# Reordering the head of a message-passing kernel: x's columns loaded in parts, sums cleared in parts, radial steps ahead of the loop

### Which function is being tuned?

```python
x_j = x[src]; v_j = x_j[:, :384].reshape(E, 128, 3)
s_j = silu(x_j[:, 384:] @ W1 + b1) @ W3 + b3
r = edge_weight[:, None]
rbf = sqrt(2.0 / R_CUT) * sin(n * pi * r / R_CUT) / r            # n = 1..20
cutoff = 0.5 * (cos(pi * r / R_CUT) + 1.0) * (r < R_CUT)
s1, s2, s3 = thirds of s_j * (rbf * cutoff @ W2 + b2)
v_msg = v_j * s1[:, :, None] + s3[:, :, None] * edge_attr[:, None, :]
x = x + segment_sum(concat(v_msg, s2), dst)
# update by node (U, V, norm, silu MLP with Wu1, Wu2), then
x = x + segment_sum(update[src], dst)
out = layernorm(x_in + x)
```

### What was edited?

- The vector columns of x are loaded by three transfers with a semaphore each (blocks 0 to 3, 4 to 7, 8), and the last, partial block by one on SyncE's queue. `table_vec` waits only for the part that it reads.
- `dst` and `src` are loaded and converted each under a semaphore of its own, ahead of the edge attributes. The transposes of `dst`, `src` and the attributes are separated; the attributes' now come after the last filter.
- The clearing of `sum_rows` is issued in three thirds, the second after the store of table block 4, the third after the last filter.
- `angles`, `near` and `remainder` of the first radial piece move ahead of the first table, `scaled`, `less_high` and `low_part` in between the tables. The cutoff's scaling moves to ScalarE, and one comparison to an earlier place.
- The first two stack rounds on TensorE and ScalarE move ahead of the loop's entry. The five clears of the counts on ScalarE move from in between the tables to behind these rounds.
- Some constants are set on VectorE instead of GpSimd; several copies and memsets of the base nodes' path are dropped (the reductions read PSUM directly).

```diff
+    CUT_SCALE = 0.5 * float(np.sqrt(np.float32(2.0 / R_CUT)))
+    FEATURES = ((0, 4), (4, 8), (8, NFULL))
...
+            def load_tail(lo, hi, done):
+                sp.dma_start(x_in[0:NTAIL, NFULL, lo:hi], x[NFULL * P:N, lo:hi]).then_inc(done, 16)
+
+            def clear_sums(k):
+
+                blocks = sum_rows.rearrange("(p b r) c -> p b (r c)", p=P, b=ZB)[:, k * ZB // 3:(k + 1) * ZB // 3, :]
+                sp.dma_start(blocks, zeros_bf[:, :].bitcast(F32).unsqueeze(1).to_broadcast((P, ZB // 3, 256))
+                             ).then_inc(S["sums_zeroed"], 16)
+
             sp.dma_start(bias_f[:, 0:C3], on_rows(b3, 3)).then_inc(S["ld_b3"], 16)
             sp.wait_ge(S["edge_pads"], 1)
             load_rows(r_r, ew, 1, S["ld_r"])
+            sp.wait_ge(S["x_pads"], 1)
+            load_tail(C3, D, S["ld_s"])
+            for n, (a, b_, done) in enumerate(((dst_i, dst, "ld_dst"), (dst_hi_i, dst, "ld_dst"), (src_i, src, "ld_src"))):
+                sp.wait_ge(S["edge_pads"], n + 2)
+                load_rows(a, b_, 1, S[done])
+            load_tail(0, C3, ld_v[2])
+            sp.dma_start(bias_f[:, C3:2 * C3], on_rows(bu2, 3)).then_inc(S["ld_w2"], 16)
+            sp.wait_ge(ld_v[1], 16)
...
             sp.wait_ge(S["dve_const"], 2)
-            sp.dma_start(sum_rows.rearrange("(p b r) c -> p b (r c)", p=P, b=ZB),
-                         zeros_bf[:, :].bitcast(F32).unsqueeze(1).to_broadcast((P, ZB, 256))).then_inc(S["sums_zeroed"], 16)
+            clear_sums(0)
+            sp.dma_start(wu1[:, :, :], Wu1.rearrange("(k p) f -> p k f", p=P)).then_inc(S["ld_weights"], 16)
+            sp.dma_start(bu1c[:, :], bu1.rearrange("(p a) -> p a", a=1)).then_inc(S["ld_weights"], 16)
+            sp.wait_ge(table_stored[4], 16)
+            clear_sums(1)
+            sp.wait_ge(S["filter_made"], NW)
+            sp.dma_start(wu2[:, :], Wu2).then_inc(S["ld_weights"], 16)
+            clear_sums(2)
             at_reg = sp.alloc_register("first_node")
             sp.wait_ge(S["tables_made"], 5)
-            sp.wait_ge(S["sums_zeroed"], 16)
+            sp.wait_ge(S["sums_zeroed"], 48)
...
+            then(g.iota(harmonic_i, pattern=[[1, N_RBF]], base=1, channel_multiplier=0))
+            then(g.tensor_copy(harmonic[:, :], harmonic_i))
+            g.tensor_scalar(harmonic[:, :], harmonic[:, :], 1.0 / (2 * R_CUT), None, ALU.mult).then_inc(S["harmonic_set"], 1)
...
+            def load_x(from_, to, lo, hi, done):
+                a.dma_start(x_in[:, from_:to, lo:hi], x[from_ * P:to * P, lo:hi].rearrange("(w p) f -> p w f", p=P)
+                            ).then_inc(done, 16)
+
+            load_x(0, NFULL, C3, D, S["ld_s"])
             for to, from_ in ((w1[:, :], W1), (b1c[:, :], b1.rearrange("(p a) -> p a", a=1)), (w3[:, :], W3)):
                 a.dma_start(to, from_).then_inc(S["ld_table_weights"], 16)
-            load_x(0, C3, S["ld_v"])
+            for done, (from_, to) in zip(ld_v, FEATURES):
+                load_x(from_, to, 0, C3, done)
...
             def zero_counts(k):
                 act.wait_ge(S["edges_turned"], 5)
                 act.wait_ge(S["span_made"], 2)
+                act.wait_ge(L["wave_made"], 1)
...
+            act.wait_ge(S["cos_in"], 1)
+            act.wait_ge(S["half_pi_set"], 6)
+            a.activation(cut_c, cut_c, ACT.Sin, bias=half_pi[:, :], scale=-float(np.pi / R_CUT)).then_inc(S["cos_done"], 1)
             take_filter(0)
-            act.wait_ge(S["cos_in"], 1)
-            act.wait_ge(S["half_pi_set"], 1)
-            a.activation(cut_c, cut_c, ACT.Sin, bias=half_pi[:, :], scale=-float(np.pi / R_CUT)).then_inc(S["cos_done"], 1)
-            act.wait_ge(S["ld_edges"], 16 * 6)
-            a.copy(src_f, src_i).then_inc(S["edges_float"], 1)
-            a.copy(dst_f, dst_i).then_inc(S["edges_float"], 1)
-            for w in range(1, 3):
+            act.wait_ge(S["cos_done"], 1)
+            a.activation(cut_c, cut_c, ACT.Identity, bias=half_c[:, :], scale=CUT_SCALE).then_inc(S["cut_scaled"], 1)
+            act.wait_ge(S["ld_src"], 32)
+            a.copy(src_f, src_i).then_inc(S["src_float"], 1)
+            take_filter(1)
+            store_table(0)
+            sine(0)
+            for w in range(2, 5):
                 take_filter(w)
                 store_table(w - 1)
+            copy_wave(0)
+            for w in range(5, NW):
+                take_filter(w)
+                store_table(w - 1)
+            store_table(NW - 1)
             for c in range(3):
                 take_attr(c)
-            for w in range(3, NW):
-                take_filter(w)
-                store_table(w - 1)
-                if 4 <= w < 4 + spans:
-                    zero_counts(w - 4)
-            store_table(NW - 1)
-            sine(0)
-            copy_wave(0)
+            act.wait_ge(S["uv_turned"], 1)
+            a.copy(uT, bank[7][:, 0:C]).then_inc(S["uv_taken"], 1)
             for b in range(WORK_TABLES, TABLES):
                 act.wait_ge(table_stored[b], 16 * through(NW, b, TABLES))
-
-            act.wait_ge(S["half_pi_set"], 5)
-            act.wait_ge(S["pool_const"], 12)
+            for q in range(2):
+                take_stack(q)
+            act.wait_ge(S["uv_made"], 1)
+            a.copy(u_uv[:, 1, :], bank[5][:, 0:C]).then_inc(S["uv_set"], 1)
+            for span in range(spans):
+                zero_counts(span)
...
+                c = min(w // 4, 2)
+                dve.wait_ge(ld_v[c], 16 if c < 2 else 32)
...
+            dve.wait_ge(S["harmonic_set"], 1)
+            angles(0)
+            near(0)
+            remainder(0)
+            dve.wait_ge(S["ld_dst"], 64)
+            v.tensor_copy(dst_f, dst_i).then_inc(S["dst_float"], 1)
+            v.tensor_copy(dst_hi_f, dst_hi_i).then_inc(S["dst_float"], 1)
+            table_vec(0)
+            dve.wait_ge(S["dst_float"], 2)
             v.tensor_reduce(most[:, :], dst_f.rearrange("g (j f) -> g j f", j=TJ), AX.X, ALU.max).then_inc(S["span_made"], 1)
             v.tensor_reduce(least[:, :], dst_hi_f.rearrange("g (j f) -> g j f", j=TJ), AX.X, ALU.min).then_inc(S["span_made"], 1)
-            table_vec(0)
+            table_vec(1)
+            dve.wait_ge(S["cut_scaled"], 1)
+            then(v.tensor_tensor(coef_c[:, :], cut_c, coef_c[:, :], ALU.mult))
+            scaled(0)
+            table_vec(2)
+            dve.wait_ge(S["edges_turned"], 1)
+            v.tensor_copy(columns(dst_c[:, :]), turned(0)).then_inc(S["edges_taken"], 1)
+            table_vec(3)
+            less_high(0)
             dve.wait_ge(S["edges_turned"], 2)
-            v.tensor_copy(columns(dst_c[:, :]), turned(0)).then_inc(S["edges_taken"], 1)
             v.tensor_copy(columns(src_c[:, :]), turned(1)).then_inc(S["edges_taken"], 1)
-            v.tensor_copy(columns(src_col), turned(1)).then_inc(S["edges_taken"], 1)
-            table_vec(1)
-            table_vec(2)
-            v.memset(next_base[:, :], 0.0).then_inc(S["dve_const"], 1)
-            dve.wait_ge(S["cos_done"], 1)
-            half = 0.5 * float(np.sqrt(np.float32(2.0 / R_CUT)))
-            then(v.tensor_scalar(cut_c, cut_c, 1.0, half, ALU.add, ALU.mult))
-            then(v.scalar_tensor_tensor(out=cut_c, in0=r_c[:, :], scalar=R_CUT, in1=cut_c, op0=ALU.is_lt, op1=ALU.mult))
-            table_vec(3)
-            then(v.tensor_tensor(coef_c[:, :], cut_c, coef_c[:, :], ALU.mult))
-
+            table_vec(4)
...
+            table_vec(9)
+            low_part(0)
+            dve.wait_ge(S["pool_const"], 10)
+            then(v.scalar_tensor_tensor(out=slow_c[:, :], in0=sh_c[:, :], scalar=-float(P), in1=src_c[:, :], op0=ALU.mult, op1=ALU.add))
             dve.wait_ge(S["base_spread"], 1)
-            v.tensor_copy(base_b[:, :], bank[0][:, 0:NG]).then_inc(S["base_taken"], 1)
+            v.tensor_copy(base_b[:, :], bank[4][:, 0:NG]).then_inc(S["base_taken"], 1)
...
                 sender_hots(0)
+                if rows_in is None:
+                    dve.wait_ge(S["counts_zeroed"], 5)
...
+            pe.wait_ge(S["dst_float"], 1)
+            turn_edges(dst_f, 0)
+            filter_of(2)
+            pe.wait_ge(S["src_float"], 1)
+            turn_edges(src_f, 1)
+            filter_of(3)
+            filter_of(4)
...
+            pe.wait_ge(S["ld_attr"], 32)
+            pe.wait_ge(S["table_vec_made"], 8)
+            for k in range(3):
+                turn_edges(ea_k[:, :, k], ATTR_BANKS[k])
             pe.wait_ge(S["ld_uv"], 32)
-            turn_(bank[2][:, 0:C], u_uv[:, 0, :], ident[:, :]).then_inc(S["uv_turned"], 1)
+            pe.wait_ge(S["table_vec_made"], 9)
+            turn_(bank[7][:, 0:C], u_uv[:, 0, :], ident[:, :]).then_inc(S["uv_turned"], 1)
             pe.wait_ge(S["uv_taken"], 1)
-            mm(bank[3][:, 0:C], uT, v_sb[:, :], start=True, stop=True).then_inc(S["uv_made"], 1)
+            pe.wait_ge(S["table_vec_made"], NW)
+            mm(bank[5][:, 0:C], uT, v_sb[:, :], start=True, stop=True).then_inc(S["uv_made"], 1)
...
```

(120 more changed lines are left out.)

43 lines of the change are left out of this document (4 added, 39 removed).

### Where does the old version spend its time?

How to read it: one execution, slowest core, us unless ns; L and a number is a source line. 1 busy time by engine, 2 the same in 40 slices (tenths; PEclk the granted TensorE clock), 3 DMA queues, 4 the chain that set the end, 5 groups by cost and what they waited for, 6 DMA issues and landing times.

```text
span 536.1 us, 14464 instructions
## 1 busy us (share of the span) xinstructions
PE 461.1 (86%) x5180; PEld 291.1 (54%) x5181; DVE 450.7 (84%) x767; ACT 442.5 (83%) x836; POOL 362.2 (68%) x395
## 2 busy tenths in 40 slices
PE   4782989888997999997989899898899899789995
PEld 3321445455654655564655565565565566468784
DVE  4587899899999999999998999999999998641192
ACT  2362999888998999899899999999999999586442
POOL 8854777777777777777777777777777777370100
PEclk9765799899999999999999999999999999979999
DMA  8945888888888888888888888888888888410022
GB/s 230 334 157 153 251 263 261 261 274 269 261 246 280 258 273 272 258 253 268 264 254 262 284 264 261 270 269 260 238 259 266 279 274 263 153 45 1 2 99 98
DMA packets 46625, 123.17 MB, mean 230 GB/s; under 512 B 9379, under 2 KB 22249, under 8 KB 46545
## 3 DMA queue, kind: packets, MB, share of 16 engines
q0 software_dynamic: 25120, 102.91, 62.1%
q1 hardware_dynamic: 16993, 13.13, 7.9%
q10 hardware_dynamic: 4432, 6.10, 3.5%
HBM read 110.11 MB, written 12.00 MB: 228 GB/s over the span
## 4 chain that ended last, share of the span: by engine, by line
PE 29%; DVE 17%; POOL 17%; issue 13%; DMA 12%; ACT 11%; ACTq 1%; DVEq 1%; SPq 0%; POOLq 0%
POOL side L590 11%; PE psum L1512 8%; DMA side<-node_table,src_c 6%; DVE side L1091 5%; POOL work L590 5%; PE psum L1369 4%; PE psum L1407 4%; ACT side L714 4%; DMA xw<-in_x 3%; ACT scratch L723 3%; PE psum L1401 3%; PE psum L1381 2%; DVE side L1088 2%; DMA work<-node_table,src_c 2%; PE psum L1362 1%
## 5 line engine op out<-in xcount | busy, mean ns | idle before, releaser
L590 POOL DMA_INDIRECT side<-node_table,src_c x234 | 236.2, 1009 | 71.3 <-issue 67.7
L714 ACT ACTIVATE side<-key_no,less_key 128x320 bf16<-128x320 f32 x314 | 160.6, 567 | 0.4
L723 ACT ACTIVATE scratch<-side,one_f 128x640 bf16<-128x640 bf16 x157 | 129.6, 825 | 0.0
L1401 PE MATMUL psum<-side,scratch 128*32 128x512 f32 x468 | 124.0, 609 | 0.3 <-DVE side L1091 0.3
L1091 DVE TENSOR_TENSOR side<-side,psum 128x768 f32<-128x768 f32 x117 | 110.7, 946 | 0.0
L590 POOL DMA_INDIRECT work<-node_table,src_c x80 | 82.5, 1032 | 36.3 <-issue 34.5
L1369 PE MATMUL psum<-w2s,scratch 128*128 128x384 bf16 x314 | 79.2, 335 | 29.8 <-DVE side L1091 23.6
L1407 PE MATMUL psum<-side,scratch 128*32 128x128 f32 x1404 | 99.1, 277 | 0.0
L1088 DVE TENSOR_TENSOR side<-side,psum 128x512 f32<-128x512 f32 x117 | 79.6, 680 | 12.0 <-DMA side<-node_table,src_c 11.5
L1407 PEld LDWEIGHTS psum<-side,scratch 128*32 128x32 f32 x1404 | 71.6, 110 | 0.1
L1381 PE MATMUL psum<-scratch 128*128 128x320 bf16 x314 | 65.6, 318 | 0.0
(11 more groups left out here) (227 smaller groups left out, 772.1 us busy)
## 6 DMA issues: line engine op xcount, KB each, us to landing
side<-node_table,src_c POOLq DMA_INDIRECT x234
sum_rows<-stage SPq DMA_DIRECT2D x208, 16.0 KB
sum_rows<-zeros_bf SPq DMA_DIRECT2D x1, 2688.0 KB, 19.3
node_table<-work ACTq DMA_DIRECT2D x8, 320.0 KB, 2.9
scratch<-sum_rows SPq DMA_DIRECT2D x10, 256.0 KB, 4.6
out<-xw SPq DMA_DIRECT2D x9, 256.0 KB
xw<-in_x ACTq DMA_DIRECT2D x1, 1728.0 KB
work<-node_table,src_c POOLq DMA_INDIRECT x80
```

The source lines that it names most:

```text
L590: g.indirect_dma_start(out=rows[i % SLOT_PAIRS][:, j, :], out_offset=None, in_=node_table, in_offset=bass.IndirectOffsetOnAxis(ap=src_c[:, ...
L714: a.activation(key_off[:, b, j, :], key_no[:, :], ACT.Abs, bias=less_key[:, t:t + 1]).then_inc(L["key_off_made"], 1)
L723: a.activation(key_hot[:, n % 2, t:t + 2, :], key_off[:, b, :, :], ACT.Relu, bias=one_f[:, :], scale=-1.0).then_inc(L["key_hot_made"], 1)
L1401: mm(bank[b][j * SPAN:(j + 1) * SPAN, :], hot[:, n % 2, t + j, 0, :], rows[s][:, j, 0:4 * C], start=first, stop=True, skip_group_check=True)
```

### How fast was the old version?

| | before |
|---|---|
| median of 3 runs | 541.85 us (537.26 to 544.62) |
| profiled execution, its own time | 537.99 us |
| its span in the profile | 536.1 us |
| PE busy | 461.1 us (86%) |
| DVE busy | 450.7 us (84%) |
| ACT busy | 442.5 us (83%) |
| POOL busy | 362.2 us (68%) |
| moved by DMA | 123.17 MB |
| clearing of `sum_rows`, one issue | 2688.0 KB, 19.3 us to landing |

### Did it help?

Run time went down by 0.8%.

| | before | after |
|---|---|---|
| median of 20 runs each | 539.52 us (535.85 to 544.62) | 534.95 us (532.09 to 539.57) |
| ratio, 95% interval | | 0.992 (0.9899 to 0.9941) |
| profiled execution, its own time | 537.99 us | 535.81 us |
| its span | 536.1 us | 533.9 us |

The change saves 539.52 - 534.95 = 4.6 us; by the interval between 3.2 and 5.4 us. The lines of after that answer to those of before follow. First VectorE's timeline (columns as in rows 1): the first table, the last table, the first product.

The account below looks back on a forecast made before the run. The prediction took the loop's start, with VectorE, ScalarE and TensorE 83 to 86% busy, to set the end. Earlier tables and overlapped radial steps and stack rounds, less late ScalarE work, started it about 7 us earlier: 534.5 us, range 528 to 541.

Parts of the forecast that it names:

- The loop keeps its length and all 7 us reach the end: Loop: with VectorE, ScalarE and TensorE 83 to 86% busy, its start 7 us earlier was to shorten the kernel by 7 us.
- The first term: Tables ahead of the loop: first table at about 16 us, last at about 35, first gather at about 40.
- the case that ends slower: Count clears on ScalarE and late sum clears delay key offsets, last tables and gathers some 3 us: 545 us; chance 0.05.
- The second term: Ahead of the loop: radial steps, two stack rounds overlap tables; about 12 us of ScalarE work follows; loop starts about 47.5 us.

### Why was the prediction right in time and wrong in its path?

The prediction gave 534.5 us, and 534.95 was measured. That they agree within 0.5 us is luck: the starting point, 541.85 us, was 2.3 us above the 539.52 us that 20 runs gave, and the gain forecast, 7.35 us, was 2.8 us above the 4.6 us (3.2 to 5.4) measured. The two errors cancel.

**The main cause.** The gain is an earlier first gather, and that depends on TensorE's no longer waiting for the edge attributes in between the filters. GpSimd runs its 314 gathers almost without a break: first to last takes 413.2 us before and 413.5 us after, so the end follows the start. The first gather came 3.75 us earlier. With only the gathers held back to 46.2 us, all else as changed, the kernel took 539.55 us (0.9998 of before, 0.9959 to 1.0037). With only the transposes of `src` and the attributes, and the wait for the attributes' transfer, put ahead of the third filter again, the first gather fell back to 47.7 us and the kernel took 541.68 us (1.0011, 0.9966 to 1.0057). Either edit takes the whole gain.

**"The loop keeps its length and all 7 us reach the end" was the step that failed.** The loop's entry did come forward as forecast: key offsets at 48.25 and first product at 48.64 us for a predicted 47.5. But the length that stays is that of the row of gathers, not of the loop. The first product's 6.4 us of lead shrank in the profiled executions to 3.6 us by the last product (464.15 against 460.54 us), near the lead of the last gather (459.63 against 456.18 us). With the entry alone pushed back, key offsets to 53.9 us, the time hardly moved: 535.25 us (0.9947 of before, 0.9917 to 0.9976; the change alone 0.992). The argument had read busy shares, 83 to 86% on three engines and 68% on GpSimd, and left GpSimd out. Its pauses are 0.3 us of issue between gathers of 0.95 us, some 90 us in all. An engine that is idle only between its own instructions is full. VectorE is nearly full too (94 to 99 us busy in each hundred between 100 and 400 us, before and after), but a first product 4.9 us later left the time where it was.

A page bears on this reading: the Trainium skill's Perfetto Trace Analysis (DMA Instruction — SWDGE (GPSIMD)) says that such an instruction's interval in the profile ends when its descriptors have been generated, not when the data has landed. By that the 0.95 us are GpSimd's own time and not the data's. The trace agrees on the landing: the first pair's second gather ended at 44.56 + 0.95 = 45.51 us, and the product that its landing released began at 48.64 us.

**The first term, x's landing plus a known stretch from first to last table (20.9 us less what leaves it), gave the right times but named one wait of two.** The first table came at 16.19 us (predicted about 16) and the last at 35.40 (predicted about 35). What the step names was there: the chain of waits of before leads back to x's transfer, which ended at 20.72 us, and the radial steps that left the stretch were worth up to 1.4 us: the last table began 1.97 us after the last filter before, 0.61 us after the change. But the distance between the first and the last table is no constant. With x in parts and the radial steps early, and only `src` and the attributes turned ahead of the third filter again, the first table stayed at 16.17 us and the last came at 40.52 us, 24.4 us later instead of 19.2. TensorE's filters set it: the last one ended at 39.92 us in that kernel, at 39.65 before and at 34.79 after. The wait of 3.46 us for the edge attributes stood in the trace of before, on TensorE, where it ended at 18.56 us, and the prediction has no row of TensorE. What x in parts is worth by itself is not shown. With x whole and the other transfers early again, the last table came at 38.10 us, 2.7 us later than after and 3.5 us earlier than before. With x in parts and the transfers early it was 37.90 us, but there TensorE made its last three filters at half the clock (first matmuls of 1.65 us), in the other at the full one (0.91 us).

**The first gather was mis-sized by 2.7 us** (40 predicted, 42.70 measured). Before, 4.8 us lay between the last table's start and the first gather (41.62 to 46.45); after, 7.3 us (35.40 to 42.70). The last third of the clearing of the sums was issued at 35.20 us, beside the last two stores. Issued earlier, it left the first gather at 40.16 us. The prediction had named these late clears, but only for the case that ends slower. The kernel with that clear moved took 533.9 us (0.9906, 0.987 to 0.9942); whether this gain over the change (0.992) is real stays open. GpSimd then waited for free slots 29 times in place of 14, so an ever earlier first gather need not pay in full.

**The second term, radial steps and stack rounds ahead of the loop, moved the entry as told** and was worth little by itself: the first product's wait of 5.03 us is ended by its gather, 0.75 us after the clears of the counts on ScalarE.

**What stays open.** The wait for base nodes ahead of the eighth filter (2.16 us in before) also went, and one of 3.52 us for `src_c` ahead of the sixth came; neither was tried by itself, and neither was x in parts with all else as changed. A few gathers take 1.5 to 1.7 us in place of 0.95; why was not tried.

### What carries over to other kernels?

Look for the engine whose row of instructions has only its own issue pauses between first and last, whatever its busy share; move that row's start, and check that its length stays. Then follow back from that start, engine by engine, to the wait that ends last: here a transfer needed late stood ahead of matmuls needed early, in one engine's program order. Where two engines come free within a fraction of a microsecond of each other, here at 20.72 and 20.91 us, removing the one wait leaves the other: read the timeline of every engine that feeds the row.

### What did the runs show of the hardware that was not expected?

A pause on TensorE in the head cost twice in these traces: the pause itself, and slower filters behind it. Columns: stretch and its length in us, busy time and instructions of TensorE, its weight loads, VectorE, ScalarE and GpSimd, TensorE's granted clock, DMA share, GB/s. In after:

```profile
12.50:18.00 5.50, 4.79 (x22) 2.29 (x20) 5.40 (x10) 3.72 (x8) 4.92 (x13) 1.00 0.57 173
18.50:24.00 5.50, 1.94 (x9) 0.96 (x9) 5.23 (x9) 1.60 (x3) 4.85 (x10) 0.88 0.98 322
24.50:34.50 10.00, 10.00 (x19) 3.40 (x17) 6.80 (x19) 1.49 (x4) 9.24 (x11) 0.50 0.67 245
```

In the run with the attributes, W2 and the clears of the sums transferred as early as before the change, and x in parts:

```profile
12.50:18.00 5.50, 3.83 (x7) 1.04 (x7) 5.34 (x8) 2.06 (x5) 4.86 (x13) 0.68 1.00 294
18.50:24.00 5.50, 5.50 (x14) 2.17 (x13) 4.48 (x6) 1.61 (x3) 4.74 (x11) 0.50 1.07 381
```

In after TensorE makes its third filter's first matmuls in 0.85 us at the full clock (2.4 GHz). It then waits 3.52 us for VectorE's `src_c`, which stands behind a radial step in VectorE's program, and the granted clock falls to 0.50 (1.2 GHz). The last five filters' first matmuls take 1.56 to 1.65 us each, although TensorE is busy throughout that stretch. Before the change it was the same: 0.91 us for the filters ahead of the pauses of 3.46 and 2.16 us, 1.57 and 1.65 us for those right behind them. In the other run GpSimd's moved clears made the bias parts late, TensorE waited 2.06 us for them ahead of the first filter at 14.17 us, and the clock was at half from about there on; its last table came 2.5 us later than in after. The Trainium skill's TensorE: Matmul & The Clock Gate (Part 1: The HAM clock gate) says that the throttled clock is the default and that activity releases it. The filters' two durations agree with the two levels of the granted clock; but in after the clock stayed low through 10.00 us, from 24.50 to 34.50 us, in which TensorE was busy throughout. Why stays open.
